# One ScalarE operation instead of two for the high parts of an attention unit

**Profile.** One profiled execution on the slowest core, in us unless ns is written; L12 is line 12 of the kernel. 1 busy time (PEld: TensorE's weight loads), 2 busy tenths in 40 slices (PEclk: granted clock), 3 DMA queues, 4 the chain that ended last, 5 costly groups with the idle time before them and its releaser, 6 DMA issues.

```text
span 668.8 us, 18809 instructions; the slowest of 8 cores (666.7 to 668.8 us)
## 1 busy us (share of the span) xinstructions
PE 658.9 (99%) x7729; PEld 571.2 (85%) x7729; DVE 542.6 (81%) x1081; ACT 521.0 (78%) x912; POOL 76.0 (11%) x46
## 2 busy tenths in 40 slices
PE   7999999999999999999999999999999999999998
PEld 5666666666999999999999999999999999688864
DVE  7897799989897798798568999863899784779936
ACT  5664668887798989898659998881999788689715
POOL 0135545474000000000000000000000000000000
PEclk9999999999999999999999999999999999999999
DMA  8999998962454342433334546372666695000403
GB/s 248 324 313 329 298 282 258 333 222 102 127 159 112 95 113 79 128 88 113 103 117 122 144 131 159 110 214 59 172 180 201 198 204 192 25 3 2 127 1 125
DMA packets 30364, 105.58 MB, mean 158 GB/s; under 512 B 3382, under 2 KB 3894, under 8 KB 30152
## 3 DMA queue, kind: packets, MB, share of 16 engines
q1 hardware_dynamic: 30280, 104.39, 52.4%
HBM read 85.47 MB, written 18.91 MB: 156 GB/s over the span
## 4 chain that ended last, share of the span: by engine, by line
PE 88%; DMA 4%; DVE 4%; ACT 3%; issue 1%; SPq 0%; DVEq 0%; ACTq 0%
PE acc L717 31%; PE yb L636 15%; PE yb L638 15%; PE yb L637 15%; DMA hT<-hT_by_tile 3%; PE xT L631 2%; PE acc L631 2%; ACT m L851 2%; PE acc L700 1%; PE acc L702 1%; PE acc L701 1%; PE yb L700 1%; DMA seq_y<-x 1%; PE yb L702 1%; PE yb L701 1%
## 5 line engine op out<-in xcount | busy, mean ns | idle before, releaser
L851 ACT ACTIVATE m<-arow,bs 128x512 int8<-128x512 f32 x480 | 306.1, 710 | 30.1 <-PE acc L717 22.3
L717 PE MATMUL acc<-vals,m 128*128 128x130 f16 x3968 | 242.4, 220 | 0.2 <-DVE acc_sb L1179 0.2
L717 PEld LDWEIGHTS acc<-vals,m 128*128 128x128 fp8e4 x3968 | 234.7, 98 | 2.1 <-issue 0.5
L636 PE MATMUL yb<-wy,hT 128*128 128x260 f16 (+1 forms) x512 | 133.6, 261 | 1.6 <-DMA hT<-hT_by_tile 1.5
L637 PE MATMUL yb<-wy,hT 128*128 128x260 f16 (+1 forms) x512 | 133.5, 261 | 0.0
L638 PE MATMUL yb<-wy,hT 128*128 128x260 f16 (+1 forms) x512 | 133.5, 261 | 0.0
L636 PE MATMUL yb<-wx,hT 128*128 128x195 f16 (+1 forms) x416 | 115.6, 278 | 0.8 <-DVE wx L1033 0.6
L638 PE MATMUL yb<-wx,hT 128*128 128x195 f16 (+1 forms) x416 | 115.5, 278 | 0.0
L637 PE MATMUL yb<-wx,hT 128*128 128x195 f16 (+1 forms) x416 | 115.5, 278 | 0.0
L1163 DVE SCALAR_TENSOR_TENSOR vals<-vals,prod 128x520 f16<-128x520 f16 x128 | 83.5, 694 | 18.3 <-ACT vals L870 18.3
L870 ACT ACTIVATE vals<-prod 128x520 f16<-128x520 f32 x128 | 74.6, 633 | 7.5 <-DVE prod L1155 7.4
(11 more groups left out here) (193 smaller groups left out, 902.0 us busy)
## 6 DMA issues: line engine op xcount, KB each, us to landing
hT<-hT_by_tile SPq DMA_DIRECT2D x87, 512.0 KB, 4.5
seq_y<-x SPq DMA_DIRECT2D x31, 512.0 KB, 10.4
hT_by_tile<-hT SPq DMA_DIRECT2D x20, 512.0 KB, 7.9
m<-adj SPq DMA_DIRECT2D x12, 512.0 KB, 10.3
arow<-a_by_head SPq DMA_DIRECT2D x16, 256.0 KB, 6.5
wst<-w_out SPq DMA_DIRECT2D x8, 512.0 KB, 5.7
hT_by_tile<-prod SPq DMA_DIRECT2D x6, 512.0 KB, 9.5
hT_by_tile<-hid SPq DMA_DIRECT2D x6, 512.0 KB, 7.6
```

The source lines that it names most:

```text
L636: pe.matmul(y, left[:, 0, k, :], hi[:, k, c0:c1], start=k == 0, stop=False)
L717: i = pe.matmul(acc[:, it, m * 2 * DC:(m + 1) * 2 * DC], mask[:, j, it * P:(it + 1) * P], vals[:, u % V_SLOTS, j, m, 0:2 * DC], start=b == ...
L851: i = act.activation(m1s[m1_slot(u)][:, j, :].bitcast(I8), arow[:, h % AROW_SLOTS, :], ACT.Sign, bias=bs[:, h, b * BLK + j:b * BLK + j + 1])
```

**Starting point.**

| what | value |
|---|---|
| time, median of 3 | 672.03 us (671.7 to 672.43) |
| time of the profiled execution | 670.61 us |
| its span on the slowest core | 668.8 us (all cores 666.7 to 668.8) |
| TensorE busy | 658.9 us, 99% |
| VectorE busy | 542.6 us, 81% |
| ScalarE busy | 521.0 us, 78% |
| granted TensorE clock, share of full | 1.0 |
| chain that ended last | TensorE 88% |

**Computes.**

```python
h = jnp.maximum(_layernorm(x, axis=-1), 0.0)
seq = (h @ W_seq).reshape(N, H, DH)
score1 = jnp.einsum('nhd,d->hn', seq, a1)
score2 = jnp.einsum('nhd,d->hn', seq, a2)
scores = jax.nn.leaky_relu(score1[:, :, None] + score2[:, None, :], negative_slope=0.2)
scores = scores + (1.0 - adj)[None, :, :] * MASK_VAL
attn = jax.nn.softmax(scores, axis=-1)
hidden = jnp.einsum('hij,jhd->ihd', attn, seq).reshape(N, D_IN)
return x + jax.nn.elu(hidden @ W_out + b_out)
```

**Patch.**

`take_vhi` waits for both products of a unit and rounds them in one operation of 2 x 8 x 65 = 1040 columns; its output goes to `vals` with the mask as the outer dimension. The semaphore `vhi_made` counts one per unit, and both operations of `lows` wait for it.

```diff
-                    for m in range(2):
-                        act.wait_ge(prod_made, 2 * u + m + 1)
-                        act.activation(vals[:, u % V_SLOTS, :, m, 0:DC], prod[:, m], ACT.Copy, scale=1.0 / LO_SCALE
-                                       ).then_inc(vhi_made, 1)
+                    act.wait_ge(prod_made, 2 * u + 2)
+                    act.activation(vals[:, u % V_SLOTS, :, :, 0:DC].rearrange("p j m e -> p m j e"), prod[:], ACT.Copy, scale=1.0 / LO_SCALE
+                                   ).then_inc(vhi_made, 1)
...
                 def lows(u):
                     for m in range(2):
                         v = vals[:, u % V_SLOTS, :, m]
-                        dve.wait_ge(vhi_made, 2 * u + m + 1)
+                        dve.wait_ge(vhi_made, u + 1)
```

**Estimate beforehand.** The prediction took TensorE to bound the kernel, with the change behind slack on VectorE and ScalarE. It added a 0.6 us stall in the last head group to 672.0 us, giving 672.6 us, range 671.5 to 674.2.

**After the run.** New time over old: 1.0034, so close to no change.

The time is 674.24 us, median of 8 runs (673.73 to 676.52), against 672.11 us for the kernel before (671.7 to 673.07). The ratio is 1.0034, with a 95% interval of 1.0022 to 1.0047: the change makes the kernel 2.1 us slower. The prediction had "within 0.2%" and a range that ends at 674.2 us.

A forecast was written before the change was run, and what follows sets the result against it.

The forecast's parts named there:

- within 0.2%: Outcome class for the whole kernel's time against the kernel before, given a chance of 0.75.
- What bounds the kernel: Whole kernel: TensorE, busy 658.9 of 668.8 us; its attention matmuls idle only 0.2 us, never for the changed values.
- The prices: ScalarE, each unit: one operation about 1.06 us against 1.16 to 1.20 for a pair, saving 0.10, over 64 units 6 us.
- Only the last head group was examined: Delay was estimated at the last head group's start; earlier groups, with projections between the units, were counted as nothing.
- The last head group: At its start: fourth high part from 589.89 to near 592.5, next from 595.88 to about 598.6; VectorE stays 1.3 us late.
- four turns of some 0.8 us each: Start of last head group: each turn of products, high parts and low parts gets some 0.8 us longer, four in a row.
- the slack of 0.7 us: Last head group: delayed low parts end at 615.47 us, TensorE wants them at about 616.2; set against a 1.3 us delay.
- the stall of 0.6 us: Last head group: TensorE waits about 0.6 us for late low parts, from slack of 0.7 us against a 1.3 us delay.
- The term of 0.6: The TensorE stall of about 0.6 us in the last head group, added to 672.0 us.
- the term counted as nothing: Earlier head groups, which have projections between the units: no loss counted.

**Why the prediction was wrong.**

**The main cause of the outcome.** The two waits that come with the single operation make VectorE start dense runs of work later. Where such a run ends in something that TensorE needs, TensorE stalls by the same amount. While attention on the second head group ran, the low parts of the fourth unit started 1.11 us later, and the stretch to the next group was 1.11 us longer (124.81 to 125.92 us). With only the first two units of each group left as two operations, 0.37 us of lateness and 0.36 us of growth were left; with only these two as one, it was 0.75 and 0.75. With two operations throughout and only the low parts' wait changed, it was 0.54 and 0.55, with only the high parts' wait changed 0.60 and 0.60. The parts of the kernel in which attention on the first three head groups runs grew by 0.55, 1.11 and 0.57 us by the median of the cores, in all 2.2 us, and by 0.43, 1.11 and 1.18 us on the cores that no load delayed, in all 2.7 us; measured are 2.1 us, with an interval of 1.5 to 3.2.

**What bounds the kernel: right.** The prediction took TensorE as the bound. It is busy 98% after the change too, and its attention matmuls sat idle for 0.3 us in all, for accumulators and not for values. Idle time of TensorE was the right place to look for a loss.

**The prices: right.** The prediction put the one operation at 1.06 us and the saving at 0.10 us per unit. It takes 1.08 us, and the next operation starts 0.97 us after it, against 1.06 us for a pair: 0.09 us saved; over the 64 units ScalarE was busy 4.7 us less, where the prediction had 6. The Trainium skill, in "Perfetto Trace Analysis", section "Optimizing Scalar/DVE Operations", puts ScalarE's overhead per instruction on SBUF at about 93 ns and says that grouping helps "if the engine is saturated". The trace agrees with the size: 0.09 us. Of ScalarE the condition is not met: it is busy 77% and waits for products.

**Only the last head group was examined: this is the step that failed.** The prediction said that the earlier groups have projections between the units, and counted nothing there. All the loss is there, 2.2 to 2.7 us. Those projections don't give slack: each needs one of two buffers that VectorE evicts in the same order of work as the low parts. The kernel before already had one wait of 0.3 us for such an eviction. TensorE's list of waits shows it as a projection's wait (L636 for `bs`), while the prediction read only the attention's row, with 0.2 us. There no slack was left, and any further lateness was paid in full. The list of waits alone would not have told everything: in the parts on the first and third group it had no wait for an eviction before the change, and lateness of 0.44 to 0.53 and of 1.18 us was still paid almost one for one. The slack is seen only in the timelines, between the end of the eviction and the projection that needs the buffer.

**The last head group: the mechanism was right, its size at the end was not.** The prediction had the fourth high parts of that group 2.6 us later and the next ones 2.7, with four turns of some 0.8 us each, which would make 3.2. Timeline of ScalarE and VectorE, core 3 of the kernel before (the first fence) and core 0 after: the mark (the reduction to `top`, with which attention on the group begins) and VectorE's low parts that start its dense run, and after the change also both high parts.

```profile
577.78 0.25 DVE L1098 TENSOR_REDUCE top<-bs 128x3 f32<-128x96 f32 x1
...
602.83 1.31 DVE L1163 SCALAR_TENSOR_TENSOR vals<-vals,prod 128x520 f16<-128x520 f16 x2 [1.95 <-ACT vals L870]
```

```profile
579.59 0.24 DVE L1097 TENSOR_REDUCE top<-bs 128x3 f32<-128x96 f32 x1
...
594.31 1.09 ACT L869 ACTIVATE vals<-prod 128x1040 f16<-128x1040 f32 x1 [0.78 <-DVE prod L1154]
...
600.19 1.07 ACT L869 ACTIVATE vals<-prod 128x1040 f16<-128x1040 f32 x1
...
605.25 1.31 DVE L1162 SCALAR_TENSOR_TENSOR vals<-vals,prod 128x520 f16<-128x520 f16 x2
...
616.59 1.30 DVE L1162 SCALAR_TENSOR_TENSOR vals<-vals,prod 128x520 f16<-128x520 f16 x2
```

From the mark the high parts start at 14.72 and 20.60 us, against 12.11 and 18.10 before: 2.6 and 2.5 us later, as forecast. The size came from other terms, which is luck: on core 0 three turns (products, high parts, low parts) added 0.60, 1.06 and 0.95 us, and the fourth none. But the low parts that start the dense run come at 25.66 us against 25.05, only 0.61 us later and not 1.3. In the kernel before, ScalarE had sat idle 0.58 us for TensorE and 1.43 us for VectorE ahead of that unit; after the change it had no idle time there, so most of the lateness was swallowed: the high parts of that unit start 24.39 us from the mark before and 24.55 us after. The low parts at 616.59 us are 0.61 us later too, within the slack of 0.7 us that the prediction had read. So the stall of 0.6 us that it forecast never came: the time from the last mark to the end is 91.2 us before and after.

**The total.** The prediction said 672.0 + 0.6 = 672.6 us. The term of 0.6 should have been 0, and the term counted as nothing should have been 2.2 us (2.7 on cores that no load delayed).

**What to carry to other kernels.**

Joining two operations saved a fixed cost on the engine that runs them, and took away the overlap of their halves with the engine ahead and the engine behind. Where the three worked hand to hand that cost far more (here 0.8 us over two units, against 0.09 us saved per unit) and the next engine in the chain kept the lateness until it had idle time. Before such a change look at every thing that the bound engine takes from the late one, evictions of accumulators above all, in every stage. A short listed wait, here 0.3 us, marks a place without slack, but a place with no listed wait can have none either: in two of the three stages here it had none. And moving one of these things ahead didn't help while the late engine had no pause before the next: with an eviction moved 1.9 us ahead, TensorE no longer waited for it, waited 1.8 us for the next thing instead, and the stage took 125.92 us as without the move.

**What the runs showed of the hardware.**

One core of the profiled execution after the change, core 4, was 3.1 to 4.4 us behind the others already at its first reduction to `top` (172.63 us, against 168.25 to 169.50), before any changed instruction runs. TensorE on that core:

```profile
132.52 0.34 PE L636 MATMUL yb<-wx,hT 128*128 128x384 f16 x1 [2.67 <-DVE hT L1020]
```

Busy time per stretch on core 4 (TensorE, weight loads, VectorE, ScalarE, GpSimd, then granted clock, DMA share and GB/s):

```profile
130.00:131.00 1.00, 0.00 (x0) 0.00 (x0) 0.97 (x2) 1.00 (x2) 1.00 (x2) 1.00 0.94 365
131.00:132.00 1.00, 0.00 (x0) 0.00 (x0) 1.00 (x3) 0.61 (x2) 1.00 (x1) 1.00 0.82 315
...
133.00:134.00 1.00, 1.00 (x6) 0.50 (x4) 0.93 (x4) 0.00 (x0) 0.44 (x1) 0.61 0.81 328
134.00:135.00 1.00, 1.00 (x4) 0.46 (x3) 1.00 (x3) 0.87 (x3) 0.00 (x0) 0.50 1.65 291
135.00:136.00 1.00, 1.00 (x5) 0.46 (x3) 0.96 (x4) 0.86 (x2) 0.00 (x0) 0.50 0.76 82
136.00:137.00 1.00, 1.00 (x6) 0.54 (x5) 0.97 (x4) 0.00 (x0) 0.00 (x0) 0.68 0.35 57
```

TensorE sat idle for 2.67 us, for VectorE's part of the transposed activations. Less than 1.5 us after it was at work again its granted clock had fallen to 0.50, the lower of its two levels (1.2 of 2.4 GHz), and it was back at 1.00 from 137 us on. By the means of these stretches, 1 us at 0.61, 2 at 0.50 and 1 at 0.68, the clock cost 0.39 + 1.0 + 0.32 = 1.7 us on top of the idle time. The kernel with two operations and the eviction moved ahead had the same 2.67 us and the same fall on its core 0, so the fall doesn't need the change; what causes it was not tested. The idle times of 1.1 us that the change brings, and one of 1.8 us in the kernel with one operation and the eviction moved ahead, were not followed by such a fall.
